# Attention scores from two-part 4-byte stacks instead of three-part bf16 ones, with maxima and scores interleaved

**Profiler page.** The page is one execution under the profiler, slowest core; times in us unless marked ns, Lnnn a source line. Parts: engine busy times, 40 slices in busy tenths (PEclk is TensorE's granted clock), DMA queues, the critical chain, the costliest instruction groups (busy, mean ns, idle before and its releaser), DMA issues.

```text
span 107.6 us, 1931 instructions; the slowest of 8 cores (106.1 to 107.6 us)
## 1 busy us (share of the span) xinstructions
PE 94.9 (88%) x667; PEld 72.4 (67%) x667; DVE 77.8 (72%) x184; ACT 51.9 (48%) x108; POOL 46.4 (43%) x69
## 2 busy tenths in 40 slices
PE   4968499999999799998999999999999999999900
PEld 1315498898878454553656659978888978898700
DVE  2474869689999969965495991838993386827991
ACT  4955484994124867977766629381031302031200
POOL 5878715449700030002399900072658728440220
PEclk9999859999999999999999999999999999999995
DMA  0897488997770830000000000000000000000022
GB/s 12 173 247 245 126 174 249 261 187 229 212 208 29 289 112 3 0 5 0 11 0 0 3 6 0 0 0 0 0 0 0 0 9 0 0 0 0 0 97 97
DMA packets 7188, 8.03 MB, mean 75 GB/s; under 512 B 1554, under 2 KB 5413, under 8 KB 7179
## 3 DMA queue, kind: packets, MB, share of 16 engines
q1 hardware_dynamic: 6800, 7.45, 25.5%
q0 software_dynamic: 352, 0.45, 1.4%
q10 hardware_dynamic: 27, 0.01, 0.0%
HBM read 4.11 MB, written 0.52 MB: 43 GB/s over the span
## 4 chain that ended last, share of the span: by engine, by line
PE 48%; DVE 23%; issue 9%; DMA 7%; POOL 6%; SPq 2%; ACT 1%; POOLq 1%; DVEq 0%
DVE row_max L1016 12%; DMA xt<-in_xt 7%; PE o_bank L516 6%; PE s_bank L399 5%; PE o_bank L399 4%; POOL qk_room L1399 4%; PE m_bank L483 4%; PE x_bank L390 3%; PE m_bank L567 3%; PE o_bank L390 3%; PE s_bank L503 3%; DVE qf L1075 2%; PE o_bank L539 2%; PE x_bank L539 2%; PE s_bank L610 2%
## 5 line engine op out<-in xcount | busy, mean ns | idle before, releaser
L1016 DVE TENSOR_REDUCE row_max<-m_bank 128x2 f32<-128x512 f32 x32 | 20.1, 683 | 2.3 <-PE m_bank L483 2.2
L798 ACT ACTIVATE probs<-s_bank 128x512 f32<-128x512 f32 x25 | 14.4, 596 | 6.3 <-PE s_bank L503 6.1
L483 PE MATMUL m_bank<-k_stack,q_stack 97*128 97x256 bf16 x64 | 12.4, 276 | 1.0 <-DVE row_max L1016 0.5
L503 PE MATMUL s_bank<-q_stack,k_stack 100*128 100x256 bf16 x50 | 9.0, 274 | 0.4 <-DMA q_stack<-top_t 0.2
L1399 POOL TENSOR_TENSOR qk_room<-qk_room 128x448 f32<-128x448 f32 (+2 forms) x6 | 5.4, 904 | 7.4 <-DVE qk_room L1118 7.2
L516 PE MATMUL o_bank<-probs,v_ones 128*32 128x256 f32 x128 | 8.6, 385 | 0.0
L428 PE MATMUL o_bank<-warm 128*128 128x512 bf16 x17 | 6.2, 533 | 2.4 <-DVE warm L1182 1.4
L1390 POOL TENSOR_TENSOR state_in<-far_in,mod_n 128x512 f32<-128x512 f32 (+1 forms) x4 | 4.1, 1056 | 9.0 <-DVE mod_n L1089 9.0
L483 PEld LDWEIGHTS m_bank<-k_stack,q_stack 97*128 97x128 bf16 x64 | 4.5, 99 | 4.0 <-DVE row_max L1016 3.0
L1399 POOL TENSOR_TENSOR qk_room<-qk_room,v_self 128x384 f32<-128x384 f32 (+3 forms) x8 | 5.8, 721 | 2.3 <-DVE v_self L1118 1.4
L1380 POOL TENSOR_TENSOR self_pv<-v_self,self_p 128x512 f32<-128x512 f32 x2 | 2.5, 1240 | 9.7 <-issue 9.7
(11 more groups left out here) (286 smaller groups left out, 279.4 us busy)
## 6 DMA issues: line engine op xcount, KB each, us to landing
q_stack<-qk_room SPq DMA_DIRECT2D x12, 128.0 KB, 3.2
k_stack<-qk_room SPq DMA_DIRECT2D x9, 128.0 KB, 2.4
x2t<-in_x2t SPq DMA_DIRECT2D x2, 258.0 KB, 6.5
xt<-in_xt SPq DMA_DIRECT2D x2, 258.0 KB, 8.2
wg<-in_wg SPq DMA_DIRECT2D x1, 512.0 KB
out<-result SPq DMA_DIRECT2D x4, 128.0 KB, 1.8
k_stack<-qk_room POOLq DMA_DIRECT2D x3, 128.0 KB, 2.7
soma_room<-in_wq SPq DMA_DIRECT2D x1, 256.0 KB, 4.3
```

The lines of the kernel that those rows point to most:

```text
L483: last = mm(dst[:, T * t:T * t + T], q_stack[b][rows, slot(h), blk(t)], k_stack[b][rows, slot(h), :], start=True, stop=True)
L503: last = mm(dst[:, T * k:T * k + T], k_stack[b][rows, slot(h), blk(k)], q_stack[b][rows, slot(h), :], start=True, stop=True)
L798: fn(probs[:, h % 8, :, :], halves(bank_of[f"a{h}", b]), ACT.Exp, scale=SCALE).then_inc(probs_ready.sem, 1)
L1016: v.reduce_max(row_max[b][:, :, h], halves(bank_of[f"m{h}", b]), AX.X).then_inc(max_ready.sem, 1)
```

**Old kernel.**

| what | before |
| --- | --- |
| time, median of 3 (range) | 108.46 us (108.36 to 108.47) |
| the profiled execution's own time | 109.44 us |
| its span on the slowest core | 107.6 us (the others 106.1 to 106.2) |
| busy PE, PEld | 94.9, 72.4 us |
| busy DVE, ACT, POOL | 77.8, 51.9, 46.4 us |
| share of the chain that ended last | PE 48%, DVE 23%, issue 9%, DMA 7%, POOL 6% |

**Computes.**

```python
query = x2 + b_self; key = concat([x + b_prev, x2 + b_self])
q, k = query @ Wq + bq, key @ Wk + bk;  v = concat([x, x2]) @ Wv + bv      # by head
score_prev = where(arange(256) < len, q @ k[:, :, :256].T / 4, -inf)       # 256 x 256 a head
score_self = sum(q * k[:, :, 256:]) / 4                                    # each row with its own key
w = softmax(concat([score_prev, score_self]))                              # exact row maximum
x1 = x + (w[..., :-1] @ v_prev + w[..., -1:] * v_self) @ Wo + bo
# second layer: sums with exponential decay, gates and a layer norm
ctx = ema(x1, tau_ctx); gated = x1 * sigmoid([x1, ctx] @ Wg + bg)
mod = 0.5 + sigmoid(gelu(x1 @ Wn1 + bn1) @ Wn2 + bn2)
temporal = sum_d softmax(blend)[d] * ema(gated * mod[d], tau[d])           # 16 decays
out = (gelu(x1 @ Wsoma + bsoma) * sigmoid(temporal @ Wtemp + btemp)) @ Wout
result = x1 + layernorm(out) * gamma + beta
```

**Change tried.** Each of q and k is now cut into two 4-byte parts (type fp32r) instead of three bf16 parts. Three pairs of parts and a mask row take 4 rows a dimension group, so a head's stack is 64 rows, and two heads share the 128 rows, even heads in the lower and odd in the upper half; the unused rows are zeroed first. Maxima are split into two parts by four VectorE steps. The first 16 maxima are issued in pairs of heads; afterwards each maximum is interleaved with the score of 16 steps before (LAG 16, was 15). The values' bursts of 16 are cut into two of 8. The tops of weights and rows are made by one copy that rounds, without the cut by a bit mask ahead of it. Projections take their products in the order top with top, rest with top, top with rest, waiting for each part separately. Batch 1's residuals of q and k and its self product move from VectorE to GpSimd, and its self keys and the self scores behind the first maxima on TensorE. Three stacks' zero fills are added on GpSimd and one on VectorE.

```diff
-PARTS = ((0, 0), (0, 1), (1, 0), (1, 1), (0, 2), (2, 0))
-MASK_ROW = DH * len(PARTS)
-TOP_ROW = MASK_ROW + 1
-NPARTS = 3
-
-
-DVE_TAUS, DVE_LOG, DVE_SOFT, DVE_EXP, DVE_BLEND, DVE_NEAR, DVE_DONE = 2, 3, 7, 9, 11, 12, 13
-ACT_EXP = 7
-POOL_VALUES, POOL_PADS, POOL_ROWS, POOL_FAR, POOL_PREPARED, POOL_BLEND = 6, 8, 10, 13, 16, 17
-
-LAG = 15
+
+HALF = P // 2
+PARTS = ((0, 0), (0, 1), (1, 0))
+STEP = len(PARTS) + 1
+MASK_ROW, TOP_ROW = STEP - 1, 2 * STEP - 1
+NPARTS = 2
+QUADS = H // NB // 2
+TOPS = 2 * NPARTS * QUADS
+TOP_COLS = 72
+
+
+DVE_TAUS, DVE_LOG, DVE_ZEROED, DVE_ROWS, DVE_SOFT, DVE_EXP, DVE_BLEND, DVE_NEAR, DVE_DONE = (
+    4, 6, 9, 11, 13, 15, 17, 18, 19)
+ACT_ALPHA, ACT_FAR, ACT_BLEND = 3, 6, 7
+POOL_ONES, POOL_ZEROED, POOL_ZEROED_Q, POOL_ZEROED_K, POOL_PADS, POOL_VALUES, POOL_FAR, POOL_PREPARED, POOL_BLEND = (
+    2, 3, 5, 6, 8, 12, 15, 18, 19)
+
+LAG = 16
 THREE = range(21)
-TOP_PADS = 9
+FOUR = range(LAG)
 TX = T + 2
-WARM = 14
+WARM = 12
...
+        four = [m_bank[0], s_bank[1], s_bank[0], m_bank[1]]
+        uses += [(f"m{n % H}", n // H, four[n % 4] if n in FOUR else m_bank[n % 2], (max_ready, n // H, n % H + 1))
+                 for n in range(B * H)]
...
+        def stack_part(eng, b, e, part, stack, n, ready, done, side):
+
+            wait(eng, ready, b, e + 1)
+            for at, pairs in enumerate(PARTS):
+                if pairs[side] == n:
+                    eng.dma_start(stack[b][at:P:STEP, :, e, :].bitcast(F32), part[b][n][:, e, :].bitcast(F32))\
+                        .then_inc(done[e][b], 16)
...
+            sp_eng.wait_ge(set_dve, DVE_ZEROED)
+            sp_eng.wait_ge(set_pool, POOL_ZEROED)
             constant_rows(sp_eng, 0)
-            stack_parts(sp_eng, 0, q_part, q_stack, (q_high, q_mid, q_low), q_stacked, 0, (0, 1))
-            stack_parts(sp_eng, 0, k_part, k_stack, (k_high, k_mid, k_low), k_stacked, 1, (1,))
-            stack_parts(sp_eng, 0, q_part, q_stack, (q_high, q_mid, q_low), q_stacked, 0, (2,))
-            stack_parts(sp_eng, 0, k_part, k_stack, (k_high, k_mid, k_low), k_stacked, 1, (2,))
+            sp_eng.wait_ge(set_dve, DVE_ROWS)
+            masked_rows(sp_eng, 0)
+            for e in range(NB):
+                for n in range(NPARTS):
+                    q_into_stack(sp_eng, 0, e, n)
+                for n in range(NPARTS):
+                    k_into_stack(sp_eng, 0, e, n)
+            sp_eng.wait_ge(set_pool, POOL_ZEROED_K)
+            constant_rows(sp_eng, 1)
+            masked_rows(sp_eng, 1)
+            wait(sp_eng, q_high, 1, NB)
+            blocks_into_stack(sp_eng, q_part[1], q_stack[1], 0, q_stacked[0][1], 0)
+            wait(sp_eng, q1_res_made, 0, NB)
+            blocks_into_stack(sp_eng, q_part[1], q_stack[1], 1, q_stacked[0][1], 0)
+            wait(sp_eng, k_high, 1, NB)
+            blocks_into_stack(sp_eng, k_part[1], k_stack[1], 0, k_stacked[0][1], 1)
+            wait(sp_eng, k1_res_made, 0, NB)
+            blocks_into_stack(sp_eng, k_part[1], k_stack[1], 1, k_stacked[0][1], 1)
...
+            def by_parts(name, done, b, weights, rows, order, each_block):
+
+                n = TX if b == 0 else T
+                for es in ((0, 1),) if b == 0 else ((0,), (1,)):
+                    for i, (w, r, needs) in enumerate(order):
+                        for need in needs:
+                            pe.wait_ge(need, 1)
+                        for e in es:
+                            if b == 0:
+                                dst = (bank_of[f"{name}{e}", b] if i else bank(f"{name}{e}", b))[:, 0:TX]
+                            else:
+                                dst = (bank_of[name, b] if i or e else bank(name, b))[:, T * e:T * e + T]
+                            for k in range(NB):
+                                last = mm(dst, weights[w][:, k, blk(e)], rows[r][:, k, 0:n], start=(i == 0 and k == 0),
+                                          stop=(i == len(order) - 1 and k == NB - 1))
+                            if i == len(order) - 1 and (each_block or e == NB - 1):
+                                last.then_inc(done.sem, 1)
...
+            def side_by_side(*products):
+
+                for n in range(NB):
+                    for one, done in products:
+                        last = one(n)
+                        if n == NB - 1:
+                            last.then_inc(done, 1)
...
-                last.then_inc(pe_max.sem, 1)
+                return one, pe_max.sem
...
-            for _ in range(3):
+            pe.wait_ge(x2_in[0], 16)
+            for _ in range(2):
                 keep_warm(o_bank[1])
-            pe.wait_ge(wq_copied, 1)
-            pe.wait_ge(wq_rested, 1)
             q_of(0)
-            pe.wait_ge(wk_copied, 1)
-            pe.wait_ge(wk_rested, 1)
             k_of(0)
             ks_of(0)
-            for _ in range(2):
-                keep_warm(m_bank[1])
             q_of(1)
-            for _ in range(2):
-                keep_warm(m_bank[1])
             k_of(1)
-            pe.wait_ge(loaded_ident, 48)
-            self_of(0)
-            ks_of(1)
+            pe.wait_ge(loaded_ident, 32)
 
             def quarters(first, product_of, b):
-                return {first + NB * n + k: (product_of, b, (n,), (k,)) for n in range(NB) for k in range(NB)}
-
-            after_max = {**quarters(0, vs_of, 0), **quarters(4, vp_of, 0), **quarters(8, vs_of, 1),
-                         **quarters(12, vp_of, 1)}
-            after_score = {12: [lambda: top_rows(1, 0)],
-                           20: [lambda: top_rows(1, 1)], 21: [blend_rows], 22: [lambda: sums_natural(0)],
+                return {first + NB * n + k: (lambda n=n, k=k: product_of(b, (n,), (k,))) for n in range(NB)
+                        for k in range(NB)}
+
+            after_max = {**quarters(0, vs_of, 0), **quarters(4, vp_of, 0),
+                         **{8 + NB * e + half: (lambda e=e, half=half: ks1_quarter(e, half)) for e in range(NB)
+                            for half in range(2)},
+                         **quarters(12, vs_of, 1), **quarters(16, vp_of, 1)}
+            ahead_of_score = {4: lambda: top_rows(0, 1), 12: lambda: top_rows(1, 0), 20: lambda: top_rows(1, 1)}
+            after_score = {1: [lambda: self_of(1)], 21: [blend_rows], 22: [lambda: sums_natural(0)],
                            25: [lambda: attended(0)], 27: [lambda: attention_out(0)],
                            29: [lambda: hidden(0)]}
-            for n in range(B * H + LAG):
-                if n >= LAG:
-                    s = n - LAG
-                    if s == 4:
-                        top_rows(0, 1)
-                    scores(s // H, s % H)
-                if n < B * H:
-                    max_scores(n // H, n % H)
-                    if n == 10:
-                        top_rows(0, 0)
-                    if n == 0:
-                        pe.wait_ge(wv_copied, 1)
-                        pe.wait_ge(wv_rested, 1)
-                    if n in after_max:
-                        product_of, b, ns, ks = after_max[n]
-                        product_of(b, ns, ks)
-                    if n == 7:
-                        self_of(1)
-                if n >= LAG:
-                    if s >= 5 and s % 4 == 1:
-                        values((s // 4 - 1) // 4, (s // 4 - 1) % 4)
-                    for stage in after_score.get(s, ()):
-                        stage()
+            for n in range(0, LAG, 2):
+                side_by_side(max_scores(0, n), max_scores(0, n + 1))
+                if n == 0:
+                    self_of(0)
+                    pe.wait_ge(wv_copied, 1)
+                    pe.wait_ge(wv_rested, 1)
+                if n == 10:
+                    top_rows(0, 0)
+                after_max[n]()
+                after_max[n + 1]()
+            for s in range(B * H):
+                n = s + LAG
+                if s in ahead_of_score:
+                    ahead_of_score[s]()
+                if n < B * H and s % 8 == 0:
+                    side_by_side(max_scores(n // H, n % H))
+                    side_by_side(scores(s // H, s % H))
+                elif n < B * H:
+                    side_by_side(max_scores(n // H, n % H), scores(s // H, s % H))
+                else:
+                    side_by_side(scores(s // H, s % H))
+                if n in after_max:
+                    after_max[n]()
+                if s >= 5 and s % 4 in (1, 2):
+                    values((s // 4 - 1) // 4, (s // 4 - 1) % 4, (s % 4 - 1,))
+                for stage in after_score.get(s, ()):
+                    stage()
...
+            def tops(b, e):
 
                 hs = slice(H // 2 * e, H // 2 * e + H // 2)
-                n = 6 * e
-                if stage == 0:
-                    wait(dve, max_ready, b, H // 2 * e + H // 2)
-                    wait(dve, self_score_ready, b, 1)
-                    v.tensor_tensor(top[b][:, :, hs], row_max[b][:, :, hs], self_score[b][:, :, hs], ALU.max)\
```

(152 more changed lines are left out.)

380 lines of the change are left out of this document (160 added, 220 removed).

**Estimate beforehand.** It took the chain to hang on load and projections, then mostly VectorE's row maxima, then PE and later VectorE with GpSimd. Sum: 108.46 - 3 (ahead of scores) - 2 (maxima) + 0.3 (new waits) = 103.8 us, range 101.8 to 106.8.

**Effect.** Slower: a run takes 20.1% more time than it did.

| what | before | after |
| --- | --- | --- |
| time, median | 108.41 us (108.15 to 108.47) | 130.51 us (130.21 to 137.54) |
| ratio | | 1.2008 (1.196 to 1.2055) |
| spans of the eight cores in the profiled execution | 106.1 to 107.6 us | 111.0 to 128.4 us |
| busy PE, DVE | 94.9, 77.8 us | 115.1, 75.1 us |

The ratio is taken from the executions without the chip's occasional slower state, so it differs a little from the quotient of the medians (1.204).

What follows compares the result with a forecast made beforehand.

Steps and rivals of the forecast that it cites:

- Pairs of products on the two halves of the array, if they overlap, return about as much: Maxima stretch, TensorE: overlapping pairs of products on both array halves would win back about the 1.52 us moved there.
- the moved 1.52 us: Batch 1's self keys on TensorE, moved from ahead of the first score product to behind the first maxima.
- Width should cost PE nothing.: TensorE products: 4-byte operands cost no more; three two-part products took 0.35 us, two bf16 score products 0.24.
- Half bursts shorten the 1.00 us in which the next row maximum waits.: Maxima stretch: halved bursts of values shorten the 1.00 us in which the next row maximum waits for its product.
- The saving of 3 us ahead of the scores: Chain ahead of the first score product: 4.0 us dropped or moved, about 1 given back for stacks' parts and DMAs.
- The term of the maxima stretch: The stretch of VectorE's 32 row maxima falls from 26.1 us to about 24, saving 2.
- The stretch of 26.1 us: Length given to the maxima stretch, 23.6 to 49.6 us, before the change; its 32 reductions are 20.1 us.
- The way to slower that the prediction named: Batch 1's late stacks and 4-byte weight loads slow the scores, giving about 110 us; chance of slower 0.10.
- The late stacks: Batch 1's residuals on GpSimd, behind three large zero fills, reach the stacks late; the 17th maximum stalls, 2 us.
- The weight loads: 4-byte weight loads, 190 ns against 99, set the scores' pace: 128 score products at up to 0.06 us more each.
- The sum for this way: Slower case: 128 score products at up to 0.06 us more each and a 2 us stall against 5 saved, about 110 us.

**Why the prediction was wrong.**

The forecast was 103.8 us (101.8 to 106.8), faster; the kernel takes 130.51 us against 108.41, 22.1 us more. The main cause is TensorE's clock. From about 34 us on some of the eight cores run at 0.50 of full clock for some 40 us, and the slowest core sets the time. With batch 1's eight 8-column self products replaced by dense ones, the 64-row products and half bursts unchanged, the kernel took 114.88 us: 15.6 of the 22.1 us, or about 16.5 with the 0.9 us that the dense ones cost. The changed kernel's own cores agree: the few that kept a mean clock of 1.000 spanned 110.4 to 111.5 us, those that stayed low 125.9 to 135.7. The rest, some 5 us, is lost at full clock.

- **No term for the clock.** This is the step that failed most. The sum took every duration from rows at clock 1.00 and never asked whether the new mixture would hold it. TensorE had no pause longer than 0.6 us in the 20 us before the fall. Three things had to meet for the long loss, and taking away any one of them saved 15 us or more. Products on 64 rows: with all 128 rows (each product then gives the sum of two heads' scores) the kernel took 111.38 us and the clock held, sparse self products and half bursts included. Whether the half-filled rows or the gaps at the changes of form do it was not taken apart; one dense 128-row product more in each step adds such changes, and the clock held with it too, at 122.98 us. The sparse self products, moved by the change to just behind the first score: dense, 114.88 us. Half bursts of values, whose products fill 32 columns each: with whole bursts alone put back it took 114.84 us; five of eight cores still fell, and all were back before 50 us. At half clock in the changed kernel even the bursts of 8 took 1.01 us instead of 0.57.

- **"Pairs of products on the two halves of the array, if they overlap, return about as much" as the moved 1.52 us.** The moved work was not returned. Only the first 16 maxima overlap: four 64-row products take 0.43 us there, against 0.48 us for four of the kernel before. From the 17th on a maximum and its score use the same half, and four take 0.67 us. Behind the first score TensorE now has nine more projection products and batch 1's eight self products, 1.86 us together, in a stretch in which it is the engine that sets the pace. With the products on all 128 rows and the interleaving and the half bursts taken back, the way from the first score to batch 0's attention output is still 24.7 us, against 23.0 before.

- **"Width should cost PE nothing."** The width cost nothing and the form did. Two 4-byte score products of 128 rows, in the order of before, took 0.24 us, just as two bf16 ones had. But the first 64-row product behind a 128-row one takes 0.31 us instead of 0.12, and the three projection products behind it 0.55 instead of 0.35, in every step. The prediction compared rows of 128-row products and never had one of the half-row form or of a change between forms. The Trainium skill, "TensorE: Matmul & The Clock Gate", section "LDWEIGHTS (loading the stationary operand)", states that a load's time goes by its columns and not by its rows; the trace agrees, 184 to 186 ns in the median for 64 rows of 4 bytes and 188 to 192 for 128. The Trainium skill, "TensorE: Matmul & The Clock Gate", section "Step-by-step: what each phase is for", states that a load is pulled ahead of running products where the row groups don't conflict or the background buffer is its target. The trace agrees for products of one form and shows the lack of it at a change: within one form a load starts 0.12 us ahead of its product, at a change of form at the same moment as the product (both at 42.15 us on a core at full clock), and the 0.2 us lost is the length of such a load. What holds the load back there no run shows.

- **"Half bursts shorten the 1.00 us in which the next row maximum waits."** True of the wait, wrong for the sum. VectorE was no longer the limit: it stood idle before its maxima, mostly for TensorE, for 15.7 us on the slowest core and 8.1 us on one that was nearly always at full clock, against 2.3 before. Two halves take 1.14 us instead of 1.00 and a second change of form falls due. With whole bursts alone a core at full clock spanned 108.7 us; the changed kernel's would be about 110.7, the 111.6 us of the dense self products less 0.9.

- **The saving of 3 us ahead of the scores was right in kind and too large.** The first score product came 3.2 us earlier on the core that the prediction read, and about 2 us earlier on the others (29.8 to 31.3 us instead of 32.1 to 32.5), since that one core had been late by itself. The term of the maxima stretch, another 2 us saved, was lost: on a core that was at half clock only for some 3 us the attention output products of batch 0 still began 3.8 us later than on the same core before. (The stretch of 26.1 us also left out its last step of 0.49 us.)

- **The way to slower that the prediction named** had two parts. The late stacks did not happen: TensorE shows no wait for batch 1's stacks. The weight loads did set the pace, at changes of form only. At full clock all losses together make about 4.6 us of span (110.7 against 106.1). With the products on all 128 rows and the interleaving and the half bursts taken back, all but about 1 us of it was gone (107.0 us on a core at full clock), and the kernel took 109.48 us against 108.61 for the kernel before beside it. The sum for this way had a slip: 128 products at 0.06 us and a 2 us stall against 5 saved give 113 us and not 110, so 110 holds only for about 0.035 us a product.

What stays open: why equal programs on eight cores part at the fall, some coming back in 4 us and some in 40. Only one execution of the changed kernel has a trace, and nothing in it foretells which cores stay low. With the products on all 128 rows and the interleaving and the half bursts taken back, one execution of seven took 120.40 us with four cores at mean clocks of 0.81 to 0.91, and nothing tells whether that is the same loss.

**What to carry to other kernels.**

Before making TensorE's products smaller in rows or columns, or cutting bursts, look at the clock row as a term of the sum: a kernel can hold 2.4 GHz with little to spare, and one sparse stretch then costs far more than its own length (0.79 us here, for about 16 us). Put sparse products beside dense ones, and keep products of one form together, since each change between 64-row and 128-row products was paid with 0.2 us. Work moved off the chain ahead of a stage is saved only if its engine has room where it goes: here 1.86 us of it was paid again. With several cores, read all their spans: three of eight at half clock set the time while the others looked nearly well.

**What the runs showed of the hardware that was not expected.**

- The granted clock fell with TensorE busy for 3.48 us (core 4) and 4.00 us (core 6) of the 4 us from 30 us on, and on core 4 it stayed at 0.50 for some 40 us, with TensorE busy for 37.91 of the 40 us from 30 us on. The Trainium skill's page "TensorE: Matmul & The Clock Gate", section "HAM oscillation — how this bites in real kernels", tells of the clock lost in pauses between bursts; here the pauses in the 20 us ahead of the fall were 0.6 us or less, so being busy did not keep it.
- More work made the kernel faster: 32 more dense products took it from 130.5 to 123.0 us.
- At half clock a half burst of 8 value products takes 1.01 us, at full clock 0.57: 1.8 times as long for half the clock.
- Two 64-row products on different halves of the array start together: four took 0.43 us, where four on the same half took 0.67.
- One VectorE step of the split of the maxima, on 16 elements of each partition, took 1.47 us the first time on core 4, where the median of its four is 0.17; it is 1.40 us of the chain to the first score there. The other seven cores each have one such step. Its cause is not shown.
